# Subtracting the row of maxima on VectorE instead of by a TensorE pass, in five of sixteen half steps

### Which function is being tuned?

```python
scores = jnp.einsum('bhqd,bhkd->bhqk', qf, kf) * scale
probs = jax.nn.softmax(scores.astype(jnp.float32), axis=-1).astype(dt)
ctx = jnp.einsum('bhqk,bhkd->bhqd', probs, v)
...
p_probs = jax.nn.softmax(p_scores.astype(jnp.float32), axis=-1).astype(dt)
p_ctx = jnp.einsum('bhqk,bhkd->bhqd', p_probs, pv)
```

### Which lines change?

In half steps 9 to 13 of slots 1 to 7 the seventh pair is left out. VectorE subtracts a tile `wide`, which holds the row of maxima on every partition, from M in PSUM, and writes to `em`, where ScalarE takes the exponential in place. M's bank counts as emptied when VectorE is done. `wide` is filled once in each slot by way of a scratch row in memory. The pattern division, at half step 12 before, is at half step 8 in all slots but slot 8. The denominators' matmul takes its ones from a column of `vp` instead of a tile of its own.

```diff
+SHIFTED = [9, 10, 11, 12, 13]
+
+def shifted_at(v, s):
+    return 1 <= v < NP and s in SHIFTED
...
-        ones = sb("ones", [P, 32])
+        wide = sb("wide", [P, 2, HALF])
...
         def x_emptied(eng, v, tile):
+            if tile[0] == "M" and shifted_at(v, tile[1]):
+                eng.wait_ge(shifted, shifts(v, tile[1]))
+                return
...
+            def widen(v):
+                for h in range(2):
+                    sp.dma_start(d["top"][h].rearrange("(p t) -> p t", t=4), ms[:, 1, h, :].bitcast(F32)).then_inc(top_stored, 16)
+                sp.wait_ge(top_stored, 32 * v)
+                if v >= 2:
+                    sp.wait_ge(shifted, len(SHIFTED) * (v - 1))
+                for h in range(2):
+                    sp.dma_start(wide[:, h, :], d["top"][h:h + 1, :].broadcast_to((P, HALF))).then_inc(wide_in, 16)
...
                 if 1 <= v < NP:
                     main_rows(v - 1, 1)
+                if 1 <= v < NP:
+                    widen(v)
...
                 elif kind == "M":
                     n = NS * (v - 1) + i
-                    if n >= 4:
+                    if n >= 4 and not shifted_at(v, i):
                         act.wait_ge(pvm_done, n - 3)
...
+                    if shifted_at(v, i):
+                        act.wait_ge(shifted, shifts(v, i))
+                        src = em[:, j:j + 2, :]
                     act.activation(em[:, j:j + 2, :], src[:, :, :], ACT.Exp, scale=MAIN_SCALE).then_inc(em_ready, 1)
...
+                if kind == "M" and shifted_at(v, i):
+                    n, j = NS * (v - 1) + i, 2 * i % 8
+                    x_wait(dve, v, tile)
+                    dve.wait_ge(wide_in, 32 * v)
+                    dve.wait_ge(pvm_done, n - 3)
+                    dve.wait_ge(added, adds((n - 4) // NS, (n - 4) % NS // NT, (n - 4) % NT))
+                    dve.tensor_tensor(em[:, j:j + 2, :], x_bank(v, tile)[:, :, :], wide[:, :, :], ALU.subtract).then_inc(shifted, 1)
...
-                    if s == 12:
+                    if s == (12 if v == NP else 8):
                         pattern_division(v - 2)
...
-                return paired(out, [(xkh, xqh), (xkh, xql), (xkl, xqh), (ykh, yqh), (ykh, yql), (ykl, yqh),
-                                    (sel[:, :], mr[:, queries])], 64)
+                pairs = [(xkh, xqh), (xkh, xql), (xkl, xqh), (ykh, yqh), (ykh, yql), (ykl, yqh)]
+                if not shifted_at(it + 1, s):
+                    pairs.append((sel[:, :], mr[:, queries]))
+                return paired(out, pairs, 64)
...
-                            mm = pe.matmul(out[r:r + 32, 0, :], ones[:, 0:32], acc[:, h, :], start=True, stop=True)
+                            mm = pe.matmul(out[r:r + 32, 0, :], vp[:, 0, 0, 0, PD:PD + 1].broadcast_to((P, 32)), acc[:, h, :], start=True, stop=True)
```

More of the change, by code:

```diff
@@ L603, in attention @@
         mr_in = [sem(f"mr_in{i}") for i in range(2)]
+        top_stored = sem("top_stored")
+        wide_in = sem("wide_in")
+        shifted = sem("shifted")
         wraw_in = sem("wraw_in")
@@ L656, in x_emptied, with shifts @@
             eng.wait_ge(x_act if kind else x_dve, n)
+        def shifts(v, s):
+            return len(SHIFTED) * (v - 1) + SHIFTED.index(s) + 1
         def adds(it, q, kt):
@@ L977, in pool_program @@
             pool.memset(vp[:, :, :, :, PD:32], 1.0).then_inc(cleared, 1)
-            pool.memset(ones[:, :], 1.0).then_inc(cleared, 1)
             pool.memset(mr[:, :].bitcast(F32), 0.0).then_inc(zeroed, 1)
@@ L1476, in x_tile @@
                     if (it, i) == (0, 0):
-                        pe.wait_ge(cleared, 2)
+                        pe.wait_ge(cleared, 1)
                     pe.wait_ge(added, adds(it, i, NT - 1))
@@ L1973, in build @@
         "sign": scratch("sign_d", (2, P, S)),
+        "top": scratch("top_d", (2, HALF)),
         "rec": scratch("rec_d", (2 * NP, 2, HALF)),
```

### What did one profiled run look like?

One profiled execution on the slowest core, in us unless ns is written; L12 is line 12 of the kernel. 1 busy time (PEld: TensorE's weight loads), 2 busy tenths in 40 slices (PEclk: granted clock), 3 DMA queues, 4 the chain that ended last, 5 costly groups with the idle time before them and its releaser, 6 DMA issues. The chain is left out here.

```text
span 791.1 us, 13921 instructions
## 1 busy us (share of the span) xinstructions
PE 755.3 (95%) x5508; PEld 478.7 (61%) x5508; DVE 581.4 (73%) x674; ACT 391.2 (49%) x498; POOL 432.9 (55%) x281
## 2 busy tenths in 40 slices
PE   5998999999999999999999999999999999999985
PEld 5875566565656565656565665565556555458875
DVE  6885656765779677957775779677857789998655
ACT  4443355555555455555555555555555455632550
POOL 1253068446944694469446943784387546553532
PEclk9999999999999999999999999999999999999997
DMA  9886760035103530263035103520443312331001
GB/s 240 269 277 235 155 121 15 2 93 96 55 1 70 107 81 1 67 109 108 2 100 109 48 2 79 98 81 1 86 84 97 111 42 76 133 101 34 1 1 54
DMA packets 98169, 68.15 MB, mean 86 GB/s; under 512 B 66806, under 2 KB 76600, under 8 KB 97848
## 3 DMA queue, kind: packets, MB, share of 16 engines
q1 hardware_dynamic: 98104, 67.25, 34.1%
HBM read 41.23 MB, written 17.04 MB: 74 GB/s over the span
## 5 line engine op out<-in xcount | busy, mean ns | idle before, releaser
L1026 POOL TENSOR_TENSOR acc<-acc,em 128x1024 f32<-128x1024 f32 x96 | 235.2, 2450 | 52.5 <-ACT em L1083 49.8
L1167 DVE TENSOR_REDUCE m2p<-xb 128x2 f32<-128x1024 f32 x128 | 156.1, 1222 | 66.6 <-PE xb L1332 66.6
L1175 DVE TENSOR_REDUCE m<-xb 128x2 f32<-128x1024 f32 x128 | 155.7, 1218 | 56.3 <-PE xb L1332 56.3
L1074 ACT ACTIVATE ep<-xb 128x1024 f32<-128x1024 f32 x128 | 131.3, 1026 | 112.0 <-PE xb L1332 111.9
L1083 ACT ACTIVATE em<-xb 128x1024 f32<-128x1024 f32 x128 | 131.1, 1024 | 93.4 <-PE xb L1332 89.1
L1368 PE MATMUL pvm<-em,cpair 128*32 128x512 f32 x1024 | 136.0, 603 | 0.0
L989 POOL TENSOR_TENSOR rot<-rot,sin 128x512 f32<-128x512 f32 x32 | 41.3, 1290 | 120.8 <-DMA rot<-raw 120.7
L1332 PEld LDWEIGHTS xb<-pq,pk 49*128 49x128 f32 x256 | 23.8, 183 | 106.4 <-issue 94.6
L1026 POOL TENSOR_TENSOR acc<-em 128x1024 f32<-128x1024 f32 x16 | 38.2, 2388 | 77.1 <-PE xb L1481 68.9
L1379 PE MATMUL pvp<-ep,vp 128*32 128x512 f32 x512 | 66.6, 592 | 0.0
L1332 PE MATMUL xb<-pq,pk 49*128 49x512 f32 x256 | 64.1, 498 | 0.0
(11 more groups left out here) (283 smaller groups left out, 1341.5 us busy)
## 6 DMA issues: line engine op xcount, KB each, us to landing
rot<-raw SPq DMA_DIRECT2D x128, 64.0 KB, 2.2
pk<-spqk_d SPq DMA_DIRECT2D x48, 128.0 KB, 4.2
sums<-rec_d SPq DMA_DIRECT2D x32, 128.0 KB, 2.9
ctx_d<-ctxr SPq DMA_DIRECT2D x14, 256.0 KB, 2.1
pq<-spqk_d SPq DMA_DIRECT2D x48, 64.0 KB, 2.3
wraw<-wst_d SPq DMA_DIRECT2D x7, 384.0 KB, 5.3
em<-in_o_w SPq DMA_DIRECT2D x1, 2048.0 KB, 7.8
vp<-vp_d SPq DMA_DIRECT2D x8, 256.0 KB, 4.8
```

Of the source, the lines that this page charges most:

```text
L1026: pool.tensor_tensor(acc[:, :, :], before, em[:, j:j + 2, :], ALU.add).then_inc(added, 1)
L1074: act.activation(ep[:, j:j + 2, :], src[:, :, :], ACT.Exp, scale=PAT_SCALE).then_inc(ep_ready, 1)
L1167: dve.tensor_reduce(m2p[:, 2 * tp:2 * tp + 2, t, kt], src[:, :, :], AX, ALU.max).then_inc(x_dve, 1)
L1175: dve.tensor_reduce(m2[:, q, :, t, kt], src[:, :, :], AX, ALU.max).then_inc(x_dve, 1)
```

### What were the times without the change?

| | |
|---|---|
| median of 3 runs | 795.0 us (790.85 to 795.71) |
| the profiled execution | 792.92 us, span 791.1 us |
| granted TensorE clock, mean | 0.988 |
| TensorE busy | 755.3 us (95%) |
| VectorE busy | 581.4 us (73%) |
| GpSimd busy | 432.9 us (55%) |
| ScalarE busy | 391.2 us (49%) |

### What happened to the run time?

Run time went up by 0.84%.

The changed kernel takes 800.28 us (median of 6 runs, 795.99 to 803.38) against 794.25 us before (6 runs): a ratio of 1.0084, 95% interval 1.0059 to 1.0108, so 4.7 to 8.6 us slower. The profiled execution took 803.38 us, the slowest of the six.

What follows compares the result with a forecast made beforehand. TensorE was taken as the bound where the change acts, busy for all 30.00 us. Up to 8 us of matmuls go, but late reductions add about 1.0 us per slot, 7 us: 802 us; predicted 801 us, between 789 and 808.

Steps and rivals of the forecast that it cites:

- the sum: Half steps 9, 11 and 12: later reductions delay TensorE's main tiles; each slot about 1.0 us longer, seven slots plus 7 us, 802 us.
- A pair is worth 0.23 us, 8 us in all, on the path: 35 half steps lose a matmul pair on TensorE, each worth 0.23 to 0.24 us, at most 8 us, all on the path.
- The subtraction takes 1.24 us: In the same half steps VectorE's 128x1024 subtraction from PSUM takes an estimated 1.24 us, from a half-width product's 0.692 us.
- The late exponential costs nothing: In the changed half steps the exponential starts later at no cost, as its reader comes half a step on.
- The division takes some 0.7 us in half step 8: Moved before 8.65 us of idle GpSimd, the division should take some 0.7 us instead of its mean of 2.26 us.
- Each slot ends about 1.0 us later: Half step 9's last reduction ends about 1.0 us later, likewise in 11 and 12; carried on, seven slots add 7 us.
- The other side, 787 us: VectorE's gaps take up the subtraction without blocking a bank; the whole 8 us of matmuls is gained; no chance of its own.

### Why was the prediction right in its size, and where its sum was wrong?

Forecast were 801 us (the sum gave 802), slower by under 1%, and the kernel takes 800.28 us. (A slot is one pass over a pair of heads, in 16 half steps; the change acts in half steps 9 to 13 of slots 1 to 7.) **The main cause of the loss is the subtraction on VectorE: it makes the reductions behind it late, these hold the PSUM banks that TensorE needs next, and that takes more than the matmuls were worth.** With the matmul pairs left out and nothing added the kernel was 4.4 us faster than before; with the subtraction in their place it is 4.7 to 8.6 us slower. With the reductions of half steps 9 to 12 cut to a quarter of their columns, and the subtraction kept, it took 791.18 us, a ratio of 0.9983 to the kernel before instead of 1.0084. The total fits the forecast partly by luck: one term was too large and one was missing.

- *A pair is worth 0.23 us, 8 us in all, on the path.* Nearly: with the pairs left out and nothing added, the five half steps lost 0.14, 0.24, 0.13, 0.25 and 0.24 us, 7.0 us over seven slots. Why less came off in half steps 9 and 11 was not followed.
- *The subtraction takes 1.24 us.* Measured 1.224 us, 1.215 to 1.227 over all 35: right.
- *The late exponential costs nothing.* Right as far as the runs show: with short reductions it starts 1.1 to 1.3 us later in its half step than before the change, and the half steps are nearly as short as without any subtraction (150.7 against 150.2 us in sum). In the changed kernel, where it is up to 1.7 us later, the product that reads it waits for it once, 0.3 us, as before.
- *The division takes some 0.7 us in half step 8.* Right (median 0.683 us), but the move has no weight: with the division back at half step 12 it took 0.68 us in slots 2 to 7 too, and the ratio is 1.0083 instead of 1.0084.
- *Each slot ends about 1.0 us later, because the last reduction of half step 9 ends about 1.0 us later, 7 us in all.* **This step failed in its size**: half steps 9 to 13 are 0.43 us longer per slot, 3.0 us in all. The mechanism was the forecast one: TensorE's waits for a main reduction went from 1.4 us in 5 to 5.3 us in 19. But counted from the first matmul of half step 9, the last reduction ends at 5.65 us where it ended at 4.99, so 0.66 us later and not 1.0. Two parts of the sum were too large. The division was put in front, but it adds nothing: in slot 1, where it does not run, the last reduction ends just as late. And the subtraction holds up the operation behind it by 1.14 us and not by the 1.24 us of the forecast, as operations that follow each other on VectorE without a wait start 1.13 to 1.14 us apart (541.53, 542.67, 543.80 in the timeline after). The main tile of half step 10 came 0.35 us later within its half step, not about 0.8.
- *Nothing is said of the other half steps.* **This term was missing**: half steps 2 and 3 are 5.8 us longer in the trace of the changed kernel; TensorE waits 3.6 us more in them, for the loads of the pattern keys and for work behind late loads. In every kernel without the pairs, faster ones too, they are 1.9 to 6.2 us longer than in the first trace of before; three traces of the kernel before have 77.0 to 78.0 us there. With the pairs back over 16 columns, so that TensorE's program is as long as before, it is 78.6 us. The shorter program moves the places where TensorE's instructions are fetched, and a fetch holds up an issue in SyncE's queue while it is under way: 68 of the 80 issues that took over 0.8 us longer than usual, in eleven traces, overlap one, though only 251 of 4,410 issues do. Without the pairs such a hold falls on loads that are needed at once. What makes the one wait for the other was not followed, and the share of this term in the median is not known, as these half steps differ by nearly 4 us between two traces of one program.
- *The other side, 787 us, if VectorE's gaps take up the subtraction.* They do not: 10.0 us lie between the half steps with the subtraction (160.2 us) and those with the pairs simply gone (150.2 us).

The two terms of the changed kernel's trace, 3.0 and 5.8 us, make more than the 6.0 us between the medians. The profiled run was the slowest of its six; in a second trace of the same program half steps 2 and 3 are 4.3 us longer than before.

### What carries over to other kernels?

Before work is moved from the bound engine to one with a quarter of its time to spare, look where on that engine's queue it lands: what counts is not its duration but how late the next operation behind it frees a buffer the bound engine wants. For operations in a row, take the distance between their starts, not the duration shown for one. When a kernel gains or loses in a stretch that an edit does not touch, repeat the old kernel's trace, then put back the instructions without their work, and see whether an instruction fetch lies beside the transfers that come late.

### What did the runs show of the hardware?

- A subtraction that reads one operand from PSUM took 1.215 to 1.227 us, whether GpSimd's sums ran beside it or not, while the division with both operands in SBUF took 0.68 us alone and mostly 2.42 us beside them. Where it began 0.18 us before a sum, it took 0.68 us as well.
- Leaving 140 instructions out of TensorE's program moved holds of 1 to 2 us in SyncE's queue to other transfers, with SyncE's own program unchanged. Of the 80 issues held for over 0.8 us, 68 overlap a fetch of TensorE's instructions.
- Four empty instructions behind each of 35 main tiles stand in no trace and left TensorE's fetches in half steps 0, 3, 6, 9 and 13 of slot 4; matmuls of 16 columns brought them back to 2, 5, 9 and 12.
- In slot 3 of the changed kernel TensorE waited 1.87 us in half step 3, and the granted clock in the stretch behind the wait was 0.69, against 1.00 in the stretch with the wait:

```profile
268.00:272.40 4.40, 2.62 (x22) 1.71 (x18) 1.84 (x2) 1.51 (x3) 4.11 (x3) 1.00 0.51 88
272.50:276.10 3.60, 3.60 (x16) 2.38 (x19) 2.36 (x2) 0.85 (x1) 3.52 (x4) 0.69 0.02 2
```

So for part of the second stretch TensorE ran at the lower of its two levels, 1.2 instead of 2.4 GHz. This half step took 10.22 us, 7.39 before. The wait, 0.56 us before, makes 1.31 us of the difference of 2.83.
